# Another order for the attention units of a fused two-layer kernel

### Which function is being tuned?

```python
xn = _layernorm(x)
s = ssm(xn)                                   # layer 0: a diagonal recurrent scan over the sequence
g = _silu(fp4_mlp(xn))                        # block-quantised gate/up/down
x = x + s * g
xn = _layernorm(x)
s = attention(xn, w_attn, b_attn, w_proj, b_proj)   # layer 1: 16 heads of 8, causal
g = _silu(moe(xn, Wg, bg, W1, b1, W2, b2))          # 8 experts of 128 -> 512 -> 128
x = x + s * g
```

### Which lines change?

The order of the units becomes another. Before, the groups came as 0 (two units), 1, 2, 3 (four units each), 0 (the other two). After, they come as 0 (two), 1 (four), 2 (two), 3 (four), 2 (the other two), 0 (the other two). The quads still go round so that four units lie between two of one quad. Groups now finish in the order 1, 3, 2, 0, which also orders their projection, gate and store. The result tile of group 3 moves from `rho` to `wz`, a buffer that the key and query parts also use, so that groups 2 and 3 can be under way together; the scheduler and VectorE wait accordingly. Three weights of the scheduler change: `pv` 1.21 to 1.46, `stay` 0.12 to 0.2, `output` (an expert's second product, L1666) 1.57 to 0.88.

```diff
-UNITS = [(0, 0), (0, 1)] + [(g, q) for g in range(1, G) for q in (2, 3, 0, 1)] + [(0, 2), (0, 3)]
-GROUPS = [1, 2, 3, 0]
-HURRY = {'max': 0.37, 'keys': -0.35, 'pv': 1.21, 'stay': 0.12, 'transpose': 0.6, 'hidden': -0.1, 'output': 1.57, 'wait': 0.2, 'most_dve': 6, 'most_act': 5}
+UNITS = [(0, 0), (0, 1), (1, 2), (1, 3), (1, 0), (1, 1), (2, 2), (2, 3), (3, 0), (3, 1), (3, 2), (3, 3), (2, 0), (2, 1), (0, 2), (0, 3)]
+GROUPS = sorted(range(G), key=lambda g: max(u for u, one in enumerate(UNITS) if one[0] == g))
+SAME_ROWS = {2: 1}
+HURRY = {'max': 0.37, 'keys': -0.35, 'pv': 1.46, 'stay': 0.2, 'transpose': 0.6, 'hidden': -0.1, 'output': 0.88, 'wait': 0.2, 'most_dve': 6, 'most_act': 5}
...
+    begun = {g: min(u for u in range(nu) if units[u][0] == g) for g in range(G)}
...
-            "normalise": lambda: ([("out", n)] + ([("heads", units[n][0] - 1)] if units[n][0] >= 2 and units[n - 1][0] != units[n][0] else []), 1.0, 0.1),
+            "normalise": lambda: ([("out", n)] + ([("heads", SAME_ROWS[units[n][0]])] if units[n][0] in SAME_ROWS and n == begun[units[n][0]] else [])
+                                  + ([("parts_k", 3), ("parts_q", 3)] if n == begun[3] else []), 1.0, 0.1),
...
-        oo = [oo0] + [rho[:, :].rearrange("p (t d) -> p t d", d=D)] * (G - 1)
+        oo = [oo0] + [y[:, :].rearrange("p (t d) -> p t d", d=D) for y in (rho, rho, wz)]
...
-                if g >= 2 and units[u - 1][0] != g:
-                    dve.wait_ge(oo_tr, g - 1)
+                if g in SAME_ROWS and units.index((g, q)) == min(v for v in range(NU) if units[v][0] == g):
+                    dve.wait_ge(oo_tr, GROUPS.index(SAME_ROWS[g]) + 1)
```

### What did one profiled run look like?

The page is one execution under the profiler, slowest core; times in us unless marked ns, Lnnn a source line. Parts: engine busy times, 40 slices in busy tenths (PEclk is TensorE's granted clock), DMA queues, the critical chain, the costliest instruction groups (busy, mean ns, idle before and its releaser), DMA issues.

```text
span 663.7 us, 12618 instructions
## 1 busy us (share of the span) xinstructions
PE 527.8 (80%) x4328; PEld 239.3 (36%) x4328; DVE 527.1 (79%) x853; ACT 411.5 (62%) x890; POOL 274.3 (41%) x340
## 2 busy tenths in 40 slices
PE   0045588566788698889899999999999999999984
PEld 0023355344362232323434344344443334423232
DVE  4796799997956998898999998999999899911025
ACT  5653023445134076776577877677787877699984
POOL 1499787780005630000224536354344354421660
PEclk9999688986657689999899999999999999999998
DMA  5400000004221242000512323232222223210112
GB/s 136 128 0 0 1 0 1 0 13 123 95 47 56 74 113 52 17 16 2 143 29 68 77 61 89 51 79 66 58 56 77 62 66 69 61 44 4 40 30 64
DMA packets 33322, 36.02 MB, mean 54 GB/s; under 512 B 6808, under 2 KB 25752, under 8 KB 33256
## 3 DMA queue, kind: packets, MB, share of 16 engines
q1 hardware_dynamic: 26174, 19.04, 10.3%
q0 software_dynamic: 6176, 15.72, 9.9%
q10 hardware_dynamic: 912, 0.46, 0.2%
HBM read 26.75 MB, written 8.45 MB: 53 GB/s over the span
## 4 chain that ended last, share of the span: by engine, by line
PE 37%; DVE 33%; ACT 10%; POOL 9%; issue 8%; DMA 2%; SPq 1%; POOLq 0%; DVEq 0%; ACTq 0%
DVE pmax L1092 15%; PE psum L1583 11%; ACT pt L1370 7%; PE psum L1542 6%; PE psum L1566 6%; PE psum L1666 3%; PE psum L1661 3%; POOL tmp L730 2%; PE psum L1537 2%; PE psum L1561 2%; DVE mlp_mem L923 1%; ACT tmp L1208 1%; PE psum L1646 1%; DVE pmax L1089 1%; DVE mlp_mem L927 1%
## 5 line engine op out<-in xcount | busy, mean ns | idle before, releaser
L1370 ACT ACTIVATE pt<-psum 128x512 f32<-128x512 f32 (+2 forms) x576 | 290.7, 595 | 98.5 <-PE psum L1566 96.5
L1092 DVE TENSOR_REDUCE pmax<-psum 128x2 f32<-128x1024 f32 (+1 forms) x256 | 291.8, 1187 | 24.8 <-PE psum L1542 23.3
L1583 PE MATMUL psum<-pt,v 128*9 128x512 f32 (+3 forms) x1280 | 148.0, 537 | 0.0
L1542 PE MATMUL psum<-ka_mem,qa_mem 56*128 56x512 bf16 (+3 forms) x640 | 112.8, 373 | 12.2 <-DVE pmax L1092 7.0
L1566 PE MATMUL psum<-qa_mem,ka_mem 59*128 59x512 bf16 (+3 forms) x640 | 107.7, 356 | 12.0 <-ACT pt L1370 8.1
L697 POOL DMA_INDIRECT mlp_mem<-in_L_ffn_W,widx x46 | 44.8, 974 | 76.0 <-DVE wgu_mem L1142 64.1
L704 POOL TENSOR_TENSOR mlp_mem<-xt 128x512 f32<-128x512 f32 x23 | 29.2, 1272 | 84.7 <-ACT xt L1353 84.6
L1542 PEld LDWEIGHTS psum<-ka_mem,qa_mem 56*128 56x128 bf16 x640 | 35.4, 98 | 70.9 <-DVE pmax L1092 31.8
L1566 PEld LDWEIGHTS psum<-qa_mem,ka_mem 59*128 59x128 bf16 x640 | 33.5, 95 | 64.4 <-ACT pt L1370 31.4
L713 POOL CAST nparts<-nmax 128x16 bf16<-128x16 f32 x16 | 4.1, 257 | 114.8 <-DVE nmax L1099 114.8
L1537 PE MATMUL psum<-mask,pick 64*128 64x128 bf16 (+1 forms) x384 | 33.6, 255 | 7.4 <-DVE pmax L1092 5.2
(11 more groups left out here) (264 smaller groups left out, 803.0 us busy)
## 6 DMA issues: line engine op xcount, KB each, us to landing
qk_scratch<-xqt SPq DMA_DIRECT2D x8, 384.0 KB, 2.5
ka_mem<-qk_scratch SPq DMA_DIRECT2D x16, 192.0 KB
qa_mem<-qk_scratch SPq DMA_DIRECT2D x64, 48.0 KB
moe_in<-zero SPq DMA_DIRECT2D x23, 64.0 KB, 1.6
wgu_mem<-moe_in SPq DMA_DIRECT2D x23, 64.0 KB, 2.3
moe_out<-wgu_mem SPq DMA_DIRECT2D x23, 64.0 KB, 1.5
x<-in_L_attn_hidden_states SPq DMA_DIRECT2D x4, 256.0 KB, 5.8
out_dram<-x SPq DMA_DIRECT2D x4, 256.0 KB, 2.3
```

Source lines behind the costliest of these rows:

```text
L1092: dve.tensor_reduce(pmax[:, u % 2, TG * jj + i:n:2 * TG, cc:cc + 1], pair[:, :, 0:w], X, ALU.max).then_inc(max_taken, 1)
L1370: act.activation(prob[:, at:at + nh, off:GN], src, ACT.Exp).then_inc(p_ready, 1)
L1542: ins = pe.matmul(pair[:, b, n * w:(n + 1) * w], qa[rows, 2 * q + h, i * P:(i + 1) * P], ka[rows, cc, 2 * q + h, 0:w], start=cc < g, stop= ...
L1583: ins = pe.matmul(bank[6][32 * j:32 * j + V1, off:GN], v9[:, kt, HQ * q + j, :], prob[:, HQ * (s % 3) + j, off:GN], start=(kt == 0), stop= ...
```

### How fast was the old version?

| | before |
|---|---|
| median of 3 runs | 665.26 us (662.19 to 665.32) |
| the profiled execution's own time | 665.6 us |
| its span | 663.7 us |
| PE (TensorE) busy | 527.8 us, 80% |
| DVE (VectorE) busy | 527.1 us, 79% |
| ACT (ScalarE) busy | 411.5 us, 62% |
| POOL (GpSimd) busy | 274.3 us, 41% |
| mean granted TensorE clock | 0.926 |

### What was predicted before the run?

TensorE was taken to bound the kernel from 240 us, with VectorE close behind and ScalarE pacing the rest from about 583 us. Terms of 1 + 2 + 1 = 4 us off 665.3 gave 661 us, between 651 and 669.

### Did it help?

New time over old: 1.007, so slower.

The changed kernel took 668.17 us (median of 6 runs, 667.88 to 670.47), the kernel before on the same chip 664.87 us (6 runs, 662.19 to 665.32). The ratio is 1.007, with a 95% interval of 1.0044 to 1.0095: slower by 0.7%, where faster was forecast. The profiled execution took 667.96 us, its span is 666.2 us, its mean granted TensorE clock 0.923.

The account below looks back on a forecast made before the run.

Parts of the forecast that it names:

- the sum: Over the whole kernel, gains of 1 + 2 + 1 = 4 us were to come off 665.3 us.
- one stretch bound by TensorE: From 240 us on, TensorE bounds the kernel with VectorE close behind: 19.73 and 18.85 of 20 us busy at 560 to 580.
- Up to 8 tiles, 15 us of tail, move ahead, worth 1 us: After the maxima end, about 583 us: up to 8 fewer tiles remain; 15 us of tail move into TensorE's little idle time, about 1 us.
- The last expert's product comes earlier and takes away the gates' wait, 2 us: In the tail: lower scheduler weight brings the product earlier, removing most of ScalarE's gate waits (1.28 us for the first), perhaps 2 us.
- More weight for staying, 1 us: In the scheduler: more weight for staying in one matmul shape, 0.12 to 0.2, may give another microsecond.
- The load of group 3's keys is needed two units earlier: At group 3's earlier start: one whole unit of maxima should cover the key load; no loss was counted.
- The other side: In the tail: last expert, bound to value tile 126 of 160, slips 6 us, delaying the gather to about 671 us; slower 0.23.

### Why was the prediction wrong?

It said 661 us, faster; the kernel took 668.17 us, 0.7% slower (ratio 1.007, 1.0044 to 1.0095).

The main cause is the new order of the units, and by the traces the loss arises between 352 and 384 us, long before the tail that the sum was about: ScalarE does 17.77 us of work there instead of 25.09, and TensorE 198 matmuls instead of 278. The prediction added up gains in the tail and charged the new order nothing from 240 to 580 us, which it took as one stretch bound by TensorE; that step failed. The order alone, with the old weights, was slower by 1.14%; the weights alone, in the old order, by 0.27%.

The path there, as the two traces show it: the tenth unit now is of group 3, whose query parts are stored late (316.30 us); its query rows therefore no longer stand ahead of the seventh unit's maxima in SyncE's queue; these are fetched at 314.29 instead of 318.58 us, and that unit begins 3.2 us earlier and ends 4.9 us earlier. The maxima of the eighth unit, however, end at 346.24 us, only 0.7 us earlier. So between the last keys of the one and the first of the other there are 8.5 us instead of 1.35, ScalarE runs nearly dry (1.12 us of work from 360 to 364 us), TensorE waits 1.47 and 1.63 us, and it goes on at half clock, 10.2 us at 0.50. 3.6 us of ScalarE's work gained before become 7.3 us lost behind. With the unit after these two made small again and the tenth left in group 3, the pause of 8.5 us stayed (and the kernel was slower still, by 2.09%, with a second loss in the tail), so it isn't the size of that unit.

Point by point:

- **Up to 8 tiles, 15 us of tail, move ahead, worth 1 us.** Nothing moved: by 580 us the values' products of 122 tiles have begun in both kernels. The maxima do not end at 583 us as before but at 602.7, since the last unit's query rows are loaded only at 587.70 us, and VectorE is mostly idle from 579 to 595 us. VectorE's lead over the exponentials was taken as given, and the new order spends it.
- **The last expert's product comes earlier and takes away the gates' wait, 2 us.** The chain came as forecast, its worth did not show: the product starts at 610.69 instead of 614.80 us, the first gate at 637.60 instead of 642.71 us without a wait. TensorE's idle time from 640 to 664 us falls from 10.9 to 7.3 us, and the last tile's product is 2.2 us late where the 152nd was 4.8 us late. About 2.6 us came back in the tail, of which the runs don't separate the gates' part. With the new weights alone, in the old order, the product started even at 600.02 us and no gate waited, and the kernel was no faster (1.0027), so no run shows that the end of this wait is worth 2 us.
- **More weight for staying, 1 us.** No run changed this weight by itself. In the old order the three weights together cost 0.27% (1.0004 to 1.005), the opposite of what was assumed. In the new order they gave back 0.4 points, 1.0114 against 1.007, with intervals that just overlap, and with them a second pause of 7.0 us, before the ninth unit, is gone.
- **"The load of group 3's keys is needed two units earlier, behind one whole unit of maxima, which should cover it."** This step failed. It asked whether one load comes in time for its own user. What the late parts changed was the order of the loads in a queue that issues one after another, and with it the time at which another unit starts. So the cost of the new order from 240 to 580 us was put at nothing; at the hand-over between two units 7.3 us of ScalarE's work went missing, and TensorE was 5.0 us behind at 580 us (an estimate: its matmuls counted at their times in the kernel before).
- **The other side: the last expert slips 6 us, 671 us.** The product came earlier, not later. The time did end on that side, but by another way, and that this rival came near it was luck.

Three parts of the cause were looked at by themselves. The late fetch of the eighth unit's maxima is not enough to explain the pause: fetched at 353.21 instead of 356.15 us they left it at 8.5 us (668.0 us), as the keys' banks and place in the queue had been fixed by the scheduler. The expert's product that waits 1.63 us for GpSimd isn't either: moved behind the next keys it left 669.25 us. And the clock, at half for 10.2 us behind the pause, is not the whole: with matmuls of constants put at the two waits it stayed at 1.00, and the time was 667.62 us, a ratio of 1.006 instead of 1.007. These matmuls took 2.27 and 2.50 us, longer than the waits, so that run delayed work as well; in it TensorE was 2.4 us behind at 400 us instead of 4.6, by the same estimate. The clock's share of the loss stays open: nearly nothing by the time, about half by that estimate.

What stays open: none of the runs closed the pause in the new order without opening another, so that the whole 0.7% would come back with it is argued, not shown. Nor did a run hold the seventh unit back in the new order, so that its early start makes the pause is read from the traces and not tested by itself. What is shown is that the new order alone makes the kernel slower, that the pause stands where the work is lost, and that over the runs the work lost up to 420 us by and large goes with the ratio, but for the one with a second loss in the tail.

### What carries over to other kernels?

Where a program fixes every queue at build time, cost a new order at its hand-overs: for each pair of neighbours, when the last product of the one is made and when the last input of the other is ready; here a unit that began 3.2 us earlier won nothing, as the input of the next came only 0.7 us earlier. Read the in-order DMA queue for what a late producer pushes behind something else: here one store at 316.30 us let six loads, 3.70 us together, change places, and the pause came some 40 us later. To compare two kernels by stretch, use the busy time of an engine that the TensorE clock doesn't stretch, and ask where the difference first turns.

### What was not expected of the hardware?

Two waits of TensorE of 1.47 and 1.63 us, with 0.39 us of matmuls between them, were followed by 10.2 us at a granted clock of 0.50, 1.2 of 2.4 GHz; TensorE was busy for 3.60 and 3.83 of 4 us in the middle of them. With 2.27 and 2.50 us of matmuls of constants put there the clock stayed at 1.00. Yet the whole clock gave back only 0.6 us of the median (668.17 to 667.62 us, in two sessions), net of what these matmuls delayed.

The Trainium skill, page "TensorE: Matmul & The Clock Gate", section "Terms", puts the penalty at about the throttled time times (1 − K/N), where K/N is the share of the clock that is granted; as an estimate by that page, 10.2 us at half rate would be 5.1 us. The time of this kernel doesn't show that much: 0.6 us came back, with intervals of the two ratios (1.0044 to 1.0095 and 1.0026 to 1.0094) that overlap, in a run that also delayed work. So the penalty is not sized by these runs.
